# Hybrid attention kernel on one core: shorter run-in, side jobs across two periods, a tail in token halves

## The diff under test

The run-in finishes attention a of batch 0 alone; of batch 1 it does the projections, part of the score products and sums, and half of the softmax. VectorE makes two of batch 0's four score products and one of its value products, and the rest of batch 1 (called rest) ends in the first period. Weight copies go to ScalarE, the loads are in another order, and the first pair's q and k are placed by copies of VectorE and ScalarE in place of transfers. A side job now begins at unit 13 of one period and ends at unit 11 of the next, so its units run from 13 to 43. GpSimd's tasks get unit numbers too. The tail does the heads product, the output product, the add and the store in halves of 256 tokens; the output products of the other three pairs are issued before the last pair's, and VectorE makes the last scale. Units of other tasks are changed as the tables show.

```diff
-        MISC_SLOTS = {0: "q1", 2: "k1", 4: "scale3-", 5: "v0", 6: "v1", 7: "v2", 8: "v3", 9: "q2", 11: "k2",
-                      13: "scale0", 14: "q3", 16: "gate_t", 17: "k3", 19: "scale1", 21: "xt+",
-                      23: "logits+", 24: "q0+", 26: "k0+", 29: "scale2"}
-        PV_SLOTS = {PAIR * p + s: (f"{p - 1}" if p else f"{NP - 1}-", cs)
-                    for p in range(NP) for s, cs in ((3, (0, 1, 2, 3)),)}
-        RECIP_SLOTS = {PAIR * p: (f"{p - 1}" if p else f"{NP - 1}-") for p in range(NP)}
-        OUT_SLOTS = {5: "3-", 16: "0", 22: "1", 31: "2"}
-        WO_SLOTS = {13: (0, 1), 14: (2,), 15: (3,)}
+        MISC_SLOTS = {0: "q1", 2: "k1", 4: "scale3-", 5: "v0", 6: "v1", 7: "v2", 8: "v3", 9: "q2", 11: "k2", 13: "scale0", 15: "q3", 17: "k3", 18: "gate_t", 19: "scale1", 20: "xt+", 23: "logits+", 24: "q0+", 26: "k0+", 28: "scale2"}
+        PV_SLOTS = {3: ("3-", (0, 1, 2, 3)), 13: ("0", (0, 1, 2, 3)), 19: ("1", (0, 1, 2, 3)), 26: ("2", (0, 1, 2, 3))}
+        RECIP_SLOTS = {0: "3-", 7: "0", 17: "1", 22: "2"}
+        OUT_SLOTS = {6: "3-", 17: "0", 19: "1", 30: "2"}
+        WO_SLOTS = {13: (0,), 14: (1, 2), 15: (3,)}
         WO_ADD = 15
-        GATE_SLOTS = (4, 7)
-        NORM_SLOT, XN_SLOT = 10, 14
-        SIDE_NORM, SIDE_XN, SIDE_XT, SIDE_QKV = 1, 3, 4, (5, 7, 9, 11)
-        A_SCORES_SLOTS = (9, 10, 11, 12, 13, 14, 15, 16)
-        A_VALUES_SLOTS = (18, 20, 22, 23, 24, 25, 26, 27)
-        A_SOFTMAX, A_EXP, A_SUMS, A_RECIP = (12, 19), (14, 20), (16, 23), 25
-        A_NORMALISE, A_OT, A_FC, A_ADD = 27, 29, 31, 31
-        B_MAX, B_EXP, B_SOFTMAX, B_QT = 13, 12, 14, 16
-        B_CTX, B_SUM, B_ATT, B_OUT = (18, 21, 23), (19, 21, 23), (25, 26), (25, 27)
-        B_OT, B_FC, B_ADD = 28, 31, 31
+        GATE_SLOTS = (3, 9)
+        NORM_SLOT, XN_SLOT = (13, 16)
+        A_NORM, A_XN, A_XT, A_QKV = 13, 13, 16, (17, 18, 21, 23)
+        A_SCORES = (21, 22, 23, 24, 25, 26, 27, 28)
+        A_VALUES = (30, 31, 33, 35, 36, 37, 38, 39)
+        A_SOFTMAX, A_EXP, A_SUMS, A_RECIP = (24, 29), (26, 29), (31, 34), 36
+        A_NORMALISE, A_OT, A_FC, A_ADD = 40, 41, 43, 43
+        B_NORM, B_XN, B_XT, B_QKV = 13, 13, 16, (17, 18, 20, 23)
+        B_MAX, B_EXP, B_SOFTMAX, B_QT = 25, 25, 25, 29
+        B_CTX, B_SUM, B_ATT, B_OUT = (31, 32, 36), (31, 34, 35), (37, 39), (38, 39)
+        B_OT, B_FC, B_ADD = 41, 43, 43
+        REST_SCORES, REST_SOFTMAX, REST_EXP = {2: 33, 3: 35}, {1: 36}, {0: 32, 1: 36}
+        REST_VALUES, REST_SUMS, REST_RECIP, REST_NORMALISE = (38, 39, 40, 41), (36, 40), 40, 42
+        REST_OT, REST_FC, REST_ADD = 43, 44, 44
+        G_SCALE = {1: "3-", 11: "0", 17: "1", 23: "2"}
+        G_MARKS, G_F_RSTD = 4, 12
+        G_SIDE_RSTD, G_SCORES, G_VALUES = 12, (18, 22, 22, 23), (24, 29, 34, 34)
+        G_REST_VALUES = (32, 36, 36, 39)
+        G_MASKS = (34, 34, 35, 37, 39, 39, 39)
...
+        OWN_SCORES, OWN_VALUES = (0, 2), (3,)
+        START_POOL = 2 * NT - len(OWN_SCORES) - len(OWN_VALUES)
...
+        START_SIDE = [(m, task) for m in range(A_AHEAD) for task in ("xt", "qkv0", "qkv1", "qkv2", "qkv3")] + \
+                     [(0, "ot"), (0, "fc")]
...
+        def first_period():
+            return Period("first", 0, "rest", 1, "a", 2, SIDE_FIRST, len(START_SIDE))
+        def a_period(k):
+            return Period("loop", k + 1, "a", k + 2, "a", k + 3, SIDE_A, k * len(SIDE_A) + filled_a)
+        def turn_period():
+            return Period("loop", B - 2, "a", B - 1, "b", 0, SIDE_TURN, filled_turn)
+        def b_period(k):
+            return Period("loop", k + (B - 1), "b", k, "b", k + 1, SIDE_B, k * len(SIDE_B) + filled_b)
+        def end_period():
+            return Period("loop", LAST - 1, "b", B - 1, None, None, SIDE_END, filled_end)
+        def last_period():
+            return Period("last", LAST, None, None, None, None, SIDE_NONE, filled_none)
...
+            a_scores_step(0, 1)
+            a_scores_step(0, 3)
+            for t in range(NT - 1):
+                a_values_step(0, t)
+            a_scores_step(1, 0)
+            a_scores_step(1, 1)
+            f_rstd_step(0)
+            a_scores_step(1, 2)
+            a_scores_step(1, 3)
+            period(first_period())
+            with pool.Fori(0, A_LOOP) as k:
+                period(a_period(k))
+            period(turn_period())
+            with pool.Fori(0, B_LOOP) as k:
+                period(b_period(k))
+            period(end_period())
+            period(last_period())
...
+            def place_first_k():
+                act.wait_ge(qk_hi_ready, 2)
+                for a, own in enumerate((LOW, HIGH)):
+                    for rows in (LOW, HIGH):
+                        nc.scalar.activation(k_twice[rows, 0, a, :], k_hi[own, :].bitcast(fp32), ACT.Copy)\
+                            .then_inc(rows_placed[0], 16)
...
+            def place_first_q():
+                dve.wait_ge(qk_hi_ready, 1)
+                for a, (own, other) in enumerate(((LOW, HIGH), (HIGH, LOW))):
+                    nc.vector.tensor_tensor(q_rows[other, 0, a, 0, :], START_BANK["q0"][own, :],
+                                            q_hi[own, :].bitcast(fp32), ALU.subtract).then_inc(rows_placed[0], 16)
+                    nc.vector.tensor_copy(q_rows[own, 0, a, :, :],
+                                          q_hi[own, :].bitcast(fp32).rearrange("p (o t) -> p o t", o=1)
+                                          .to_broadcast([FD, 2, T])).then_inc(rows_placed[0], 16)
+                dve.sem_inc(qk_lo_ready, 1)
...
             def tail():
                 recip_step(LAST, NP - 1)
-                out_step(LAST, NP - 1)
-                wo_step("tail", None, PERIODS)
+                dve.wait_ge(recip_ready, PERIODS * NP)
+                nc.vector.tensor_tensor(
+                    scale_w[:, :, :, :],
+                    gate[:, :, FH - 2:FH].rearrange("p t (a o) -> p t a o", o=1).to_broadcast([P, NT, 2, FD]),
+                    recip[:, :, :].rearrange("p a (t o) -> p t a o", o=1).to_broadcast([P, NT, 2, FD]),
+                    ALU.mult).then_inc(scale_ready, 1)
+                dve.wait_ge(scale_t_ready, PERIODS * NP)
+                for g, (first, cols) in enumerate(HALVES):
+                    dve.wait_ge(heads_ready, PERIODS * NP + g)
+                    nc.vector.tensor_tensor(out_t[:, NP - 1, cols], LAST_HEADS[g][:, 0:HALF], scale_t[:, cols],
+                                            ALU.mult).then_inc(heads_scaled, 1)
+                for g, (first, cols) in enumerate(HALVES):
+                    dve.wait_ge(side_full, filled_tail + g + 1)
+                    nc.vector.tensor_tensor(x_all[:, 2 * B - 1, cols], LAST_WO[g][:, 0:HALF],
+                                            x_all[:, 2 * B - 1, cols], ALU.add).then_inc(f_x_done, 1)
...
             def start():
-                links = Links(s_chain, 0, A_AHEAD * START_LINKS)
+                links = Links(s_chain, 0, START_LINKS)
                 f_links = Links(f_chain, 0, 2)
-                a_norm(links, 0, True)
+                dve.wait_ge(loaded_first, 16)
+                a_norm(links, 0)
+                dve.wait_ge(loaded_second, 16)
+                norm_step(links, 1, f_stats, f_mv, f_var, s_var_ready)
+                side_xn("a", 0)
+                dve.wait_ge(s_rstd_ready, 2)
+                xn_step(1, f_mv, f_rstd, f_xn, s_xn_ready)
                 nc.vector.memset(s_qkv[:, :, 3 * C:3 * C + AH], 1.0).then_inc(ones_done, 1)
                 nc.vector.memset(b_k[:, :, :, :], 0.0).then_inc(ones_done, 1)
-                side_xn("a", 0)
-                dve.wait_ge(w_turned, 1)
-                nc.vector.tensor_copy(a_w[:, 0:2 * C], scores[0][:, 0:2 * C]).then_inc(w_copied, 1)
-                nc.vector.tensor_copy(a_w[:, 2 * C:3 * C].rearrange("p (d t) -> p d t", d=AD),
-                                      scores[0][:, 2 * C:3 * C].rearrange("p (t d) -> p d t", d=AD))\
-                    .then_inc(w_copied, 1)
-                nc.vector.tensor_copy(a_fc[:, :], scores[0][:, 3 * C:4 * C]).then_inc(w_copied, 1)
-                nc.vector.tensor_copy(b_w[:, :], scores[1][:, 0:3 * C]).then_inc(w_copied, 1)
-                nc.vector.tensor_copy(b_out[:, :], scores[1][:, 3 * C:4 * C]).then_inc(w_copied, 1)
-                own_product(links, 0, 0, 3)
-                a_scores_sum("start", 0, 3)
-                a_scores_sum("start", 0, 0)
-                dve.wait_ge(s_xn_ready, 1)
-                a_norm(links, 1, True)
-                a_scores_sum("start", 0, 1)
-                a_softmax("start", links, 0, 0)
-                dve.wait_ge(s_xt_ready, 1)
-                side_xn("a", 1)
+                own_scores(links, 0)
+                a_scores_sum(0, 0, own=True)
+                own_scores(links, 2)
+                a_scores_sum(0, 1)
+                a_softmax(links, 0, 0, start_max)
+                a_scores_sum(0, 2, own=True)
+                a_scores_sum(0, 3)
+                a_softmax(links, 0, 1, start_max)
```

(315 more changed lines are left out.)

576 lines of the change are left out of this document (301 added, 275 removed).

## The computation

```python
x = x + attn_a(layernorm(x))   # 16 heads of width 8; each token attends over its own 16 heads
x = x + ffn(layernorm(x))      # softmax attention over 512 tokens, 8 heads of width 64, heads gated by the top 3
x = x + attn_b(layernorm(x))   # causal linear attention in buckets of 64 tokens, 16 heads
x = x + ffn(layernorm(x))      # the same weights again

# attn_a
scores = einsum('bshd,bstd->bsht', Q, K) / sqrt(8)
out = einsum('bsht,bstd->bshd', softmax(scores), V).reshape(b, s, 128) @ Wfc.T
# ffn
gate = top-3 of sigmoid(x @ Ws), zero elsewhere
attn = softmax(einsum('bhid,bhjd->bhij', q * scale, k)); out = einsum('bhij,bhjd->bhid', attn, v)
proj = einsum('bhtd,hde->bhte', out, Wo) + bo;  result = einsum('bhte,bth->bte', proj, gate)
```

## The kernel as it stood

| what | value |
|---|---|
| time, median of 3 runs | 1265.4 us (1265.3 to 1266.94) |
| profiled execution, its own time | 1268.3 us |
| its span in the trace | 1266.6 us |
| PE (TensorE matmul) busy | 1118.8 us, 88% |
| DVE (VectorE) busy | 889.5 us, 70% |
| ACT (ScalarE) busy | 842.5 us, 67% |
| POOL (GpSimd) busy | 441.2 us, 35% |
| mean granted TensorE clock | 0.96 |

### Its profile

One profiled execution on the slowest core, in us unless ns is written; L12 is line 12 of the kernel. 1 busy time (PEld: TensorE's weight loads), 2 busy tenths in 40 slices (PEclk: granted clock), 3 DMA queues, 4 the chain that ended last, 5 costly groups with the idle time before them and its releaser, 6 DMA issues.

```text
span 1266.6 us, 21241 instructions
## 1 busy us (share of the span) xinstructions
PE 1118.8 (88%) x6552; PEld 783.9 (62%) x6552; DVE 889.5 (70%) x1662; ACT 842.5 (67%) x1989; POOL 441.2 (35%) x280
## 2 busy tenths in 40 slices
PE   2126899898999989899999999999999999999997
PEld 1124567566656756666676666766676676667674
DVE  6997988979788888975665566665655665565542
ACT  1104777676767777686776768677777777677774
POOL 7662847657473756711111111111111111111100
PEclk7556999999999999999999999999999999999999
DMA  3003323232333223223332333233332322333330
GB/s 116 0 0 84 84 61 81 68 83 50 74 83 83 66 58 83 66 65 78 84 72 58 77 83 77 56 83 91 76 70 70 83 72 60 91 84 92 84 92 9
DMA packets 56942, 90.07 MB, mean 71 GB/s; under 512 B 8648, under 2 KB 14800, under 8 KB 56912
## 3 DMA queue, kind: packets, MB, share of 16 engines
q1 hardware_dynamic: 56912, 89.70, 30.2%
HBM read 3.68 MB, written 2.10 MB: 5 GB/s over the span
## 4 chain that ended last, share of the span: by engine, by line
PE 67%; DVE 19%; ACT 6%; issue 6%; DVEq 0%; DMA 0%; POOL 0%; SPq 0%; ACTq 0%; POOLq 0%
PE heads_out L1279 17%; PE turned L1261 13%; PE scores L1253 8%; PE scores L1254 7%; DVE s_o L953 4%; PE misc L1207 4%; PE misc L1209 3%; PE misc L1208 3%; PE side L1315 3%; DVE neg_max L865 3%; ACT probs L659 3%; DVE a_s L918 2%; DVE f_xn L812 2%; PE side L1292 2%; PE misc L1231 1%
## 5 line engine op out<-in xcount | busy, mean ns | idle before, releaser
L865 DVE TENSOR_REDUCE neg_max<-scores 128x1 f32<-128x512 f32 x512 | 347.4, 681 | 268.4 <-PE scores L1254 267.5
L659 ACT ACTIVATE probs<-scores,neg_max 128x512 f32<-128x512 f32 x512 | 355.8, 695 | 101.3 <-DVE neg_max L865 99.5
L665 ACT ACTIVATE probs_t<-turned 128x512 f32<-128x512 f32 x512 | 308.1, 602 | 146.2 <-PE turned L1261 145.0
L1261 PE MATMUL turned<-ident,probs 128*128 128x128 f32 x2048 | 309.7, 274 | 16.1 <-ACT probs L659 15.7
L1261 PEld LDWEIGHTS turned<-ident,probs 128*128 128x128 f32 x2048 | 248.1, 141 | 80.5 <-ACT probs L659 31.6
L1253 PE MATMUL scores<-k_lo,q_rows 128*128 128x512 f32 x512 | 256.5, 501 | 5.8 <-DMA k_twice<-k_hi 5.8
L1279 PE MATMUL heads_out<-probs_t,v_sb 128*64 128x512 f32 x1024 | 236.7, 605 | 0.7 <-ACT probs_t L665 0.7
L531 POOL TENSOR_TENSOR scale_w<-gate,recip 128x512 f32<-128x512 f32 x64 | 67.1, 1048 | 423.6 <-DVE recip L870 423.6
L1254 PE MATMUL scores<-k_twice,q_rows 128*128 128x512 f32 x512 | 203.5, 398 | 0.0
L1279 PEld LDWEIGHTS heads_out<-probs_t,v_sb 128*64 128x64 f32 x1024 | 68.4, 138 | 128.8 <-issue 127.9
L404 POOL TENSOR_TENSOR a_prod<-a_p,s_qkv 128x2048 f32<-128x2048 f32 x27 | 124.7, 4617 | 57.5 <-ACT a_p L685 27.2
(11 more groups left out here) (149 smaller groups left out, 1507.5 us busy)
## 6 DMA issues: line engine op xcount, KB each, us to landing
q_rows<-q_hi SPq DMA_DIRECT2D x128, 256.0 KB, 3.8
k_twice<-k_hi SPq DMA_DIRECT2D x256, 128.0 KB, 2.9
q_rows<-q_lo SPq DMA_DIRECT2D x128, 128.0 KB, 3.7
out_dram<-x_all SPq DMA_DIRECT2D x8, 256.0 KB, 2.4
probs_t<-in_L_ffn_Wkv_dram SPq DMA_DIRECT2D x1, 512.0 KB
x_all<-in_L_attn_a_x_dram SPq DMA_DIRECT2D x1, 256.0 KB, 2.7
probs_t<-in_L_ffn_Wq_dram SPq DMA_DIRECT2D x1, 256.0 KB
wo<-in_L_ffn_Wo_dram SPq DMA_DIRECT2D x1, 256.0 KB
```

The costliest lines, as they stand in the source:

```text
L659: nc.scalar.activation(probs[:, u % 4, :], scores[u % 3][:, :], ACT.Exp, bias=neg_max[:, u:u + 1], accum_out=row_sum[:, u:u + 1]).then_inc ...
L665: nc.scalar.activation(probs_t[:, h % 4, :, t * P:(t + 1) * P], turned[u % 2][:, :].rearrange("p (c q) -> p c q", c=NT), ACT.Copy)\
L865: nc.vector.tensor_reduce(neg_max[:, u:u + 1], scores[u % 3][:, :], AX.X, ALU.max, negate=True)\
L1261: last = nc.tensor.transpose(tile_of(turned[u % 2], c), probs[:, u % 4, c * P:(c + 1) * P], ident[:, :])
```

## Expected

It took VectorE, with TensorE waiting, to bound the run-in and TensorE the periods. From 1265.4 us, minus 35 (run-in), 7 (tail) and 5 (periods) gave 1218 us, range 1203 to 1234.

## Measured

Faster: a run takes 4.2% less time than it did.

The changed kernel takes 1212.43 us (median of 4 runs, 1211.22 to 1212.62) against 1266.17 us of the kernel before beside it: ratio 0.9575, 95% interval [0.9562, 0.9587], faster by 53.7 us.

A forecast was written before the change was run, and what follows sets the result against it.

The forecast's parts named there:

- 35 us less in the run-in: Run-in: batch 0's add near 57 us and 13 us from there start the first score near 70 us, minus 35 us.
- 7 in the tail: Tail, 12.9 us from last heads matmuls to end of add: halves, with other pairs' output products done before, minus 7 us.
- 5 in the periods: Periods: total work unchanged; attention a periods may recover some of 8 us per 160; minus 5, between minus 20 and plus 12.
- Its two terms: Run-in: batch 0's add near 57 us instead of 74.8; then 13 us instead of 29.7 to the first score.
- The moved work: First period: the rest of batch 1 runs where other periods run an ending attention, so no price was counted.
- The way to the other side: Periods: TensorE 3.5 us behind VectorE or GpSimd in each of 16 costs 56 us, about 1279 us; slower given 0.06.

## Review

### Why the prediction was right

The forecast was 1218 us, from 35 us less in the run-in, 7 in the tail and 5 in the periods; the time came to 1212.4 us. In the traced spans the run-in gave 37.3 us, periods 1 to 15 together 15.0, and the last period with the tail 3.7. (That is 56 us where the medians differ by 53.7: the profiled execution of the kernel before, 1268.3 us, was longer than its median.) So the run-in was sized well, the periods gave three times what was counted, and the end about half.

**The run-in is the main cause, and it was sized rightly as a whole.** Up to the first score matmul the kernel before took 104.56 us and the changed one 67.20: 37.4 of the 55.9 us that the traced spans differ by. The forecast said 35.

**Its two terms were wrong and cancelled, which was luck.** The first said that batch 0's attention would be added near 57 us in place of 74.8: 9 us from batch 1's work moved behind it, and an estimated 9 from dividing the products, ScalarE's copies and earlier loads. It was added at 46.3. The second gave 13 us from there to the first score; it took 20.9. Both miss one mechanism. VectorE operations with two tensor operands in SBUF, and its copies and scalar operations from SBUF, were held up when they came while GpSimd was at work on a product. In the kernel before, GpSimd's and VectorE's timelines read:

```profile
32.95 6.38 POOL L404 TENSOR_TENSOR a_prod<-a_p,s_qkv 128x2048 f32<-128x2048 f32 x1 [1.29 <-ACT a_p L685]
```

```profile
34.90 4.45 DVE L778 TENSOR_TENSOR ws_lo<-raw_ws,ws_hi 128x8 fp32r<-128x8 f32 x1
```

and VectorE's in the changed kernel, where the second operand is a copy in PSUM, with GpSimd at work on a product as well:

```profile
43.99 0.16 DVE L909 TENSOR_TENSOR ws_lo<-raw_ws,misc 128x8 fp32r<-128x8 f32 x1
```

A subtraction of 8 elements a partition took 4.45 us and ended as GpSimd's product did (39.35 and 39.33 us); with a PSUM operand it took 0.16. GpSimd can be the one that waits: this product took 6.38 us where others took 4.48, and two weight subtractions within its first 2 us were not held up (0.68 and 1.21 us). The change puts such operands into PSUM up to the add, so the add came earlier than forecast: with the operands back in SBUF and nothing else changed, it came at 55.95 us, close to the forecast 57, the first score 9.6 us later, and the kernel took 1225.55 us, 13.1 more, with the first period 3.9 us longer as well. Behind the add two operations still read SBUF alone. The scaling of the norm (5.17 us, 1.10 in the kernel before) and the copy of the first q (4.22 us, 0.69 for the same copy a little later) were held up, by 7.6 us together, and the second stretch came out 7.9 us longer than forecast. The Trainium skill, "SBUF — State Buffer", section "Who interferes with whom", says that VectorE and GpSimd share a pair of ports that one holds for a whole instruction, and that VectorE needs it for two SBUF inputs or in its two-port modes; these traces agree: with the operands back in SBUF a subtraction of 512 elements a partition ended 0.55 us behind GpSimd's product, and the one of 8 elements in the kernel before 0.02 us behind it.

**About half of the run-in's gain is batch 1's work.** On the chain of waits of the kernel before, its operations take 21.5 us ahead of the first score, held-up time included: 11.1 us ahead of the add (a product at 63.74 us and two sums), and behind it these sums and softmax steps:

```profile
77.08 2.20 DVE a_s L918
79.31 0.70 DVE a_max L930
80.03 2.65 DVE a_s L931
...
84.18 2.21 DVE a_s L918
86.41 0.70 DVE a_max L930
87.13 1.96 DVE a_s L931
```

The changed kernel has one sum of batch 1 ahead of the add, 2.3 us, and another in a gap behind it. This, about 19 us, and the 9.6 us of the operands make up some 29 of the 37.4. The rest is an open remainder: VectorE's first product begins 4.6 us earlier (12.00 against 16.60 us), and what the earlier loads, ScalarE's copies and the other division of products gave each was not tried.

**The moved work was counted as free, and it was not quite.** The first period grew by 2.7 us, and the half of a job by which everything now lags came back in period 15, 4.7 us longer now that it holds the end of the last job. That the place among the units hides most of it was shown: with all the rest of batch 1 at the first two units TensorE waited 24.2 us for it, the first period took 91.3 in place of 80.3 us, and the kernel 1222.7 us.

**The tail's 7 us were right for the tail alone, and about half was given back.** From the end of the last period on there are 7.0 us less, but the output products of the first two pairs now lie in the last period, which is 3.3 us longer as a whole: 3.7 us net. The windows of the kernel before and of the changed one (length; PE, PEld, DVE, ACT, POOL busy; granted clock; DMA) show a second source of the gain, which the forecast did not name:

```profile
1250.90:1254.30 3.40, 3.38 (x8) 1.00 (x10) 0.00 (x0) 0.00 (x0) 0.00 (x0) 0.50 0.00 0
```

```profile
1200.90:1208.40 7.50, 7.03 (x57) 4.79 (x55) 1.70 (x4) 1.20 (x2) 0.00 (x0) 1.00 0.01 2
```

In the kernel before, TensorE had stood idle for 0.99 and 0.69 us shortly before the last heads product and began it at half the clock (0.50, that is 1.2 GHz): 5.31 us for what took 3.58 us at 2.4 GHz. With other pairs' products in those gaps the clock stayed at 1.00, and each half took 1.88 us.

**The periods' 5 us were expected in the wrong place.** They were to come beside attention a, where TensorE was idle most; these five periods gave 2.9 us, and the eight beside attention b gave 19.5. Two such periods of the kernel before and two of the changed one, by windows (columns as above):

```profile
834.50:979.70 145.20, 139.95 (x854) 99.90 (x852) 88.43 (x202) 105.54 (x251) 23.19 (x32) 1.00 0.33 76
```

```profile
790.00:930.40 140.40, 139.55 (x853) 100.11 (x852) 88.77 (x203) 105.77 (x251) 23.04 (x32) 1.00 0.33 78
```

TensorE's busy time is the same; its idle time fell from 5.25 to 0.85 us. Its timeline names two of the waits of the kernel before:

```profile
871.33 0.50 PE L1207 MATMUL misc<-xt_lo,w_hi 128*128 128x512 f32 x1 [0.99 <-ACT scale_t L636]
...
878.04 0.65 PE L1303 MATMUL side<-ident,a_s 128*128 128x128 f32 x4 [0.84 <-DVE x_all L880]
```

The first is the projection of q at unit 14, right behind the scale at unit 13 in the same bank; the new places have it at 15. The second is a transpose of the side job at unit 16, right behind the add at 15 in the other bank; the longer job has it at 29. Yet it is not one wait for each half of the change. With longer jobs at the old places, and with new places for the old jobs, both of these waits are gone, and another stands in their place (who waited for whom over two periods: total, times, longest):

```profile
PE side L1511 <- POOL b_ctx L648: 1.8, 2, 0.9
```

```profile
PE misc L1224 <- DVE k_lo L840: 1.2, 2, 0.6
```

The period is 71.3 us with either half, 72.6 with neither and 70.2 with both; TensorE's idle time in it is 1.3, 1.4, 2.6 and 0.4 us. Why each half removes both waits was not followed.

**The way to the other side was real, but not for the change.** It was that new places leave TensorE behind the other engines by some us a period. With the new places alone the periods beside attention a took 78.4 us and the kernel 1298.4; with the longer jobs and the old places 86.5 to 87.6 us and 1312.6. There softmax subtractions fell onto GpSimd's products and took up to 4.8 us for 0.69; with the new places alone the cause is open. With the places and the jobs of the change together these periods take 71.8 us.

### What to carry to other kernels

Before VectorE's work is cut, look whether its operations take longer than the same form elsewhere in the trace, and whether they end with a GpSimd instruction: here one operand in PSUM, or GpSimd at rest, took the delay away. Work put ahead of a pipeline to fill it should be as little as the first stage needs; here the rest cost 2.7 us among the first period's units in place of 13.7 at once, and the lag of half a job was paid with 4.7 us near the end. A table of task places belongs to the lengths of the jobs beside it: here either one without the other made the kernel 31 to 45 us slower than before, and both together made it faster.

### What the runs showed of the hardware that was not expected

- VectorE operations on 8 or 32 elements a partition took 4.45 and 3.02 us (0.16 and 0.17 undisturbed) while GpSimd worked on a product of 128x2048; GpSimd is held up too, with two products 11.78 us in the run with SBUF operands and 8.99 us in the changed kernel. VectorE's sums (one SBUF operand) took 2.2 to 2.3 us with GpSimd's products beside them or not.
- Idle stretches of 0.99 and 0.69 us were followed by half the granted clock in the last heads product of the kernel before, 1.7 us more for that one group.
